# Next block's products ahead of the decays, transposes moved later in the units, x of Wo loaded two tiles ahead

## The diff under test

In `walk_state` the next block's transposes, low-rank product and first K products stand ahead of the transposed decays of the block's first tile, and norms are regrouped. In the units the transposes of the next block's x (`turned`) move from behind the first Q product to behind the last K product; at the last head the low-rank product comes ahead of A; the transposes of the gated output move to the last tiles of a unit. The end of the first block's last unit moves into the G products of the next block. In Wo the load of x runs two tiles ahead, not one. No operation is added or left out.

```diff
--- before.py
+++ after.py
@@ -272,12 +272,14 @@
     for b in (3, 2, 1, 0):
         n, m = b - 1, b - 2
         for i in range(PTILES[b]):
-            E.p_ET(b, i)
             if i == 0 and b:
                 for k in range(PTILES[n]):
                     E.p_T(n, k)
+            if i:
+                E.p_ET(b, i)
             E.p_K(b, i, 0)
-            E.p_mul(b, i, 0)
+            if i:
+                E.p_mul(b, i, 0)
             if b and i == 0:
                 E.p_gk(n)
             elif b and i < 3:
@@ -285,17 +287,22 @@
                 E.p_L1(n, 4 * i - 1)
                 E.p_scan(n, 2 * i - 2)
             E.p_K(b, i, 1)
-            E.p_mul(b, i, 1)
             if b and i < 2:
                 E.p_L1(n, 4 * i)
                 E.p_L1(n, 4 * i + 1)
+            if i == 0:
+                E.p_ET(b, 0)
+                E.p_mul(b, 0, 0)
+            E.p_mul(b, i, 1)
             if b and i in (1, 2):
                 E.p_scan(n, 2 * i - 1)
             if m >= 0:
-                if 1 <= i <= PTILES[m]:
-                    E.p_nm(PBASE[m] + i - 1)
-                if i < PTILES[m]:
-                    E.p_st(PBASE[m] + i)
+                for k in ((), (0,), (1, 2), (3,))[i]:
+                    if k < PTILES[m]:
+                        E.p_nm(PBASE[m] + k)
+                for k in ((0,), (1, 2), (3,), ())[i]:
+                    if k < PTILES[m]:
+                        E.p_st(PBASE[m] + k)
             elif b == 0:
                 if i:
                     E.m_nm(BASE[1])
@@ -304,8 +311,6 @@
                 E.p_M(0, ((b + 1, 2 * i - 2), (b + 1, 2 * i - 1)), b == NB - 2 and i == 1, False)
             elif b == 0:
                 E.p_M(0, ((1, 2 * i), (1, 2 * i + 1)), False, False)
-        if m >= 0 and PTILES[m] == 4:
-            E.p_nm(PBASE[m] + 3)
         if b == 1:
             E.m_load(BASE[1])
             E.m_load(BASE[1] + 1)
@@ -358,8 +363,6 @@
     for h in range(H):
         walk_unit(E, 0, h)
     walk_G(E, 1)
-    E.end(H - 1)
-    E.out(H - 1)
     walk_OT(E, H - 1)
 
 
@@ -398,6 +401,9 @@
         if 2 <= g < 2 + n:
             for j in range((g - 2) * m // n, (g - 1) * m // n):
                 gla_piece(E, u, j)
+        if b == 1 and E.flag1 and g == 5:
+            E.end(u)
+            E.out(u)
     E.g_marked(b)
 
 
@@ -438,12 +444,10 @@
     u, ns = 4 * b + h, sides(b, h)
     m = 1 + TILES[b] if h else 0
     if h == 3 and u + 1 < NU:
-        if j == 0:
-            E.A(u - 1)
-        elif j <= ns:
-            side(E, b, h, j - 1)
+        if j < ns:
+            side(E, b, h, j)
         else:
-            E.C(u - 1, j - 1 - ns)
+            gla_piece(E, u - 1, j - ns)
     elif j < m:
         gla_piece(E, u - 1, j)
     else:
@@ -469,7 +473,7 @@
         else:
             E.K(u, g - 2)
         E.scatter()
-        if g == 0:
+        if g == 3:
             turned(E, b, h)
         for j in range(g * m // 4, (g + 1) * m // 4):
             piece(E, b, h, j)
@@ -491,8 +495,8 @@
                 E.scan(u + 1, i)
             if i == min(2, nt - 1):
                 E.gates_b(u + 1)
-        if o is not None and i < TILES[o // 4] // 2:
-            E.OT(o, i)
+        if o is not None and i >= nt - TILES[o // 4] // 2:
+            E.OT(o, i - nt + TILES[o // 4] // 2)
     if o is not None:
         E.put(o)
     if h:
@@ -525,6 +529,8 @@
         q = g // 2
         if g % 2 == 0:
             E.wo_head(q)
+        if g == 4:
+            E.wo_load(4)
         E.wo_half(q, g % 2)
         if g < 2:
             E.OT(u - 1, g)
@@ -550,8 +556,8 @@
         if q == 10:
             E.fit()
         E.wo_head(q)
-        if q + 1 < NT:
-            E.wo_load(q + 1)
+        if q + 2 < NT:
+            E.wo_load(q + 2)
         if 3 <= q < 7:
             E.load_e(0, 4 * q - 12, 4 * q - 8)
         elif 7 <= q < 11:
```

## The program it belongs to

```python
xn = layernorm(x)                                   # x: 4 x 4096 x 1024, LN without weights
# gated linear attention, 4 heads, key 256 and value 512 wide per head
q, k, v = xn @ Wq, xn @ Wk, xn @ Wv
g = log_sigmoid(xn @ Wgk1 @ Wgk2 + bgk2) / 16       # Wgk1 is 1024 x 16: the low-rank product
for each chunk of tokens:                           # b = running sum of g inside the chunk
    qg, kd = q * exp(b) / 16, k * exp(-b)
    o = tril(qg @ kd.T) @ v + qg @ S
    S = exp(b_last) * S + (k * exp(b_last - b)).T @ v
attn = (rmsnorm(o) * rms_w * silu(xn @ Wg)) @ Wo
# mixture of 4 experts, 2 per token
w, idx = softmax(top2(xn @ gate_W + gate_b))
y_e = layernorm(relu(layernorm(xn @ W1[e] + b1[e]) * g1[e] + be1[e]) @ W2[e] + b2[e]) * g2[e] + be2[e]
out = x + attn + xn + sum_e w[e] * y_e              # over the two experts of the token
```

## Baseline

| | |
|---|---|
| time, median of 3 runs | 1173.2 us (1172.15 to 1279.97) |
| profiled execution | 1173.43 us, slowest core's span 1171.9 us |
| spans of cores 0 to 7 | 1171.9, 1161.3, 1164.9, 1160.5, 1165.0, 1161.1, 1166.6, 1161.6 us |
| TensorE matmul busy, core 0 | 1015.0 us (87%) |
| VectorE, ScalarE, GpSimd busy | 659.1 (56%), 566.0 (48%), 206.6 us (18%) |
| chain that ended last, by engine | TensorE 56%, issue 14%, VectorE 11%, DMA 9%, ScalarE 6% |

### Its profile

The page is one execution under the profiler, slowest core; times in us unless marked ns, Lnnn a source line. Parts: engine busy times, 40 slices in busy tenths (PEclk is TensorE's granted clock), DMA queues, the critical chain, the costliest instruction groups (busy, mean ns, idle before and its releaser), DMA issues.

```text
span 1171.9 us, 20679 instructions; the slowest of 8 cores (1160.5 to 1171.9 us)
## 1 busy us (share of the span) xinstructions
PE 1015.0 (87%) x5569; PEld 501.7 (43%) x5678; DVE 659.1 (56%) x1342; ACT 566.0 (48%) x1157; POOL 206.6 (18%) x236
## 2 busy tenths in 40 slices
PE   3889978788989988998899989688999999989982
PEld 1344435444444444443444434334444444444441
DVE  4048855543667357843796311125777777757762
ACT  4354545444554455544343211206666666757762
POOL 6000001010110010001042420101222322222311
PEclk9899998799999998999999999899999999989996
DMA  9990005340352363318434899826654454444444
GB/s 208 206 231 4 37 20 137 63 102 24 100 126 73 73 122 77 90 55 150 76 107 163 243 345 333 286 81 154 130 97 83 81 93 98 82 82 82 82 60 69
DMA packets 52262, 138.42 MB, mean 118 GB/s; under 512 B 6784, under 2 KB 19120, under 8 KB 51600
## 3 DMA queue, kind: packets, MB, share of 16 engines
q0 software_dynamic: 32560, 85.05, 37.7%
q10 hardware_dynamic: 11808, 26.22, 6.8%
q1 hardware_dynamic: 7776, 25.69, 6.3%
HBM read 129.38 MB, written 61.71 MB: 163 GB/s over the span
## 4 chain that ended last, share of the span: by engine, by line
PE 56%; issue 14%; DVE 11%; DMA 9%; ACT 6%; DVEq 1%; ACTq 1%; POOLq 0%; POOL 0%; SPq 0%
PE pb L1163 11%; PE pb L1211 9%; PE pb L1335 9%; PE pb L1298 7%; DMA out<-s_y,s_list 6%; PE pb L1182 5%; PE pb L1197 4%; PE pb L1249 3%; PE pb L1256 2%; ACT s_z L1729 2%; DMA s_xr<-x_tm 2%; DVE s_xgT L2274 2%; PE pb L1095 1%; PE pb L1238 1%; DVE s_bn L1749 1%
## 5 line engine op out<-in xcount | busy, mean ns | idle before, releaser
L1335 PE MATMUL pb<-s_we,s_xgT 128*128 x586 | 143.9, 389 | 33.8 <-DVE s_rf L1756 24.2
L1375 PE MATMUL pb<-s_we,s_hT 128*128 x623 | 148.3, 381 | 0.0
L1211 PE MATMUL pb<-s_wv,s_xnT 128*128 128x512 bf16 x561 | 140.6, 395 | 3.9 <-ACT s_L L1566 0.8
L1298 PE MATMUL pb<-s_wo,s_ogl 128*128 128x512 bf16 x563 | 133.6, 389 | 7.6 <-DVE s_xr L2229 5.6
L1163 PE MATMUL pb<-s_wg,s_xnT 128*128 128x512 bf16 x562 | 131.6, 389 | 7.7 <-ACT s_silu L1599 6.9
L2028 DVE SCALAR_TENSOR_TENSOR s_W<-s_W,s_eb,pb 128x512 bf16<-128x512 bf16 x144 | 101.0, 742 | 41.9 <-PE pb L1256 40.8
L1712 ACT ACTIVATE s_hT<-pb,s_gbs 128x128 bf16<-128x128 bf16 x312 | 116.4, 458 | 5.7 <-PE pb L1362 5.7
L1335 PEld LDWEIGHTS pb<-s_we,s_xgT 128*128 128x128 bf16 x624 | 61.9, 99 | 114.9 <-issue 54.9
L2542 POOL DMA_INDIRECT out<-s_y,s_list x39 | 61.8, 1584 | 256.6 <-DVE s_rf L1756 239.1
L1729 ACT ACTIVATE s_z<-pb,s_rf 128x512 bf16<-128x512 f32 x78 | 56.4, 773 | 99.2 <-DVE s_rf L1756 99.2
L1163 PEld LDWEIGHTS pb<-s_wg,s_xnT 128*128 128x128 bf16 x576 | 56.9, 100 | 77.0 <-issue 13.7
(11 more groups left out here) (198 smaller groups left out, 1465.1 us busy)
## 6 DMA issues: line engine op xcount, KB each, us to landing
wb_d<-W POOLq DMA_DIRECT2D x32, 512.0 KB, 8.4
s_we<-wb_d ACTq DMA_DIRECT2D x64, 256.0 KB, 7.4
s_xr<-x_tm ACTq DMA_DIRECT2D x18, 512.0 KB, 5.1
out<-s_xr SPq DMA_DIRECT2D x18, 512.0 KB, 4.7
s_ogl<-og_d SPq DMA_DIRECT2D x16, 512.0 KB
s_x<-x_tm POOLq DMA_DIRECT2D x12, 512.0 KB, 5.5
og_d<-s_ogT POOLq DMA_DIRECT2D x12, 512.0 KB
s_wg<-Wg POOLq DMA_DIRECT2D x4, 1024.0 KB, 25.0
```

The costliest lines, as they stand in the source:

```text
L1211: t = e.matmul(out=bk[bi], lhsT=s_xnT[(b + 1) % 2][:, dc, i * 128:(i + 1) * 128], rhs=s_wv[:, h, dc, :], start=(dc == 0), stop=(dc == NDC ...
L1298: e.matmul(out=bk[bi], lhsT=s_ogl[par][:, vc // 4, c * 4 + vc % 4, :], rhs=s_wo[:, vc, dm * 512:(dm + 1) * 512], start=(vc == 0), stop=False)
L1335: t = e.matmul(out=bk[bi], lhsT=s_xgT[s % 4][:, dc, :], rhs=slots.window(("w", s, hf), s_we[0][dc], 512), start=(dc == 0), stop=(dc == NDC ...
L1375: e.matmul(out=bk[bi], lhsT=s_hT[s % 2][:, dc, :], rhs=slots.window(("w", s, hf), s_we[1][dc], 512), start=(dc == 0), stop=False)
```

## Timing with the edit

Change in run time: -1.2%.

The changed kernel takes 1157.8 us (median of 4 runs, 1156.93 to 1161.95) against 1172.7 us: ratio 0.9884, 95% interval 0.9852 to 0.9916. So it is 1.2% faster, and the cores that set the end have changed sides. Single runs fall into a slower state (one of the kernel before, at 1279.97 us), and ratios and averages over cores leave such runs out.

The account below looks back on a forecast made before the run. The even cores were taken to set the end, with TensorE the bound on core 0. Savings of 23 us, less about 4 us of new waits, gave about 19 us and so 1154 us, range 1144 to 1166.

Parts of the forecast that it names:

- The state branch of the odd cores: Odd cores, transposes, low-rank and K products ahead of the decays: counts only if an odd core ends later than an even one.
- The later transposes of the next block's x: Core 0, three products later: of the 15.7 us wait for ScalarE's normalised tile, 10 us counted as saved.
- the foreseen wait for banks: Core 0, moved transposes of x: they need accumulators VectorE must free, for which TensorE already waits 4.7 us.
- The seam after the first block: Core 0, transposes of the gated output: their longer wait for VectorE's scaling, 4.1 us, counted as 4 us saved.
- The 4.5 us that the transposes of the gated output wait behind the gates' bank: Core 0: this wait behind the gates' accumulator only passes to the next V product, so no saving.
- The low-rank product a piece earlier: Core 0, last head: the gates wait 5.0 us for the low-rank product; 4 us counted as saved.
- A second tile of lead for x of Wo: Core 0, Wo: it waits 5.6 us for x, which the added lead should cover; 5 us counted as saved.
- About 4 us were to come back as new waits: Core 0: TensorE runs closer behind VectorE and ScalarE, so about 4 us of the savings return.
- The strongest way to the other side: Removed waits were VectorE's and ScalarE's catch-up slack, accumulators held longer, x still queued: about 1177 us; no separate chance given.

## Looking back

### Why the time was right though its sum was not

The forecast was 1154 us, 19 us less than before, and 1157.8 us were measured, inside the range of 1144 to 1166. But the forecast took the even cores to set the end and to gain 19 us. They gained 28.1 us (core 0: 1171.9 to 1143.8; 26.9 by averages over runs), and odd cores, late by the state branch, set the end. One miss hid the other, so that the time came out so close is in part luck.

The kernel became faster above all by one move, the transposes of the next block's x behind the last K product of a unit instead of the first Q product. With the state branch in its old order the kernel took 1151.0 us, and with these transposes moved back as well 1162.9: that is 11.9 of the 22.9 us between 1151.0 and the 1173.9 us of the kernel before in the same runs. The other 11.0 us belong to the other moves together; how they divide is not shown.

The main cause that the outcome stopped at 1.2% is in the odd cores' state branch: the change puts the transposes of a block's first tile of decays behind that tile's K products, right ahead of those of the second tile. Both use one PSUM bank, which ScalarE frees by a copy, and the copy stands in ScalarE's queue behind the exponentials and the logarithm of the low-rank product. On core 1 TensorE waited 12.7 us there, against 3.7 before, and the state branch grew from 196.4 to 209.7 us. With only this move undone and all else as changed the branch took 195.0 us and the kernel 1148.2 us (ratio 0.9776 against 0.9884 for the whole change); with the whole order of the branch undone it took 1151.0; with the new order alone in the kernel before it took 1.4% more than before. So about 1% of the time, some 10 us, was lost there of a possible 2.2%.

The Trainium skill, "PSUM — Partial Sum Buffer", section "Engine vs sequencer instructions", says that ScalarE's queue is strictly first in, first out. The trace agrees: the transposes that the copy waited for were done at 103.05 us, and it started at 104.89, behind two exponentials and a logarithm of the low-rank product.

Point by point:
- The state branch of the odd cores was to count only if it made an odd core later than an even one. The condition was right and is what happened, but it had no price. The even cores' own expected gain of 19 us would have taken them to 1152.9 us, below the odd core's 1161.3, so the odd core's path had to be summed as well: it is the failed step. The new order lengthened the branch by 13.3 us on core 1. The lead of 10.6 us over the odd core was also that of one execution: over seven other runs of the kernel before it was 3.6 us on average.
- The later transposes of the next block's x were to save 10 us of their 15.7 us wait. Mis-sized: with the state branch in its old order, undoing this move made the even cores end 12.8 us later. By core 0's waits it gave less than 10: the transposes' wait fell from 15.7 to 1.4 us, and this 1.4 is all that came of the foreseen wait for banks at the transposes, but the second K product's wait for VectorE rose from 2.3 to 10.1. That leaves 6.5 us. TensorE's busy time fell as well, by 8.3 us (1008.9 to 1000.6), as fewer products ran at the lower clock, and the sum had nothing for that.
- The seam after the first block, where the scaling of the last gated output now comes among the next block's G products, was to save 4 us. Mis-sized: the wait for the scaling fell from 4.1 to 0.7 us, but a wait behind it, named only "issue", rose from 2.3 to 4.9, and from the first G product to the first Q product the path went from 30.4 to 28.9 us: 1.5 us.
- The 4.5 us that the transposes of the gated output wait behind the gates' bank were to pass to the next V product. They did, and grew: they fell to zero at the transposes, and the V products' wait for that bank rose from 0.8 to 6.8 us.
- The low-rank product a piece earlier, 4 us: about right in the gates' wait for it, 5.0 to 1.5 us.
- A second tile of lead for x of Wo, 5 us. Core 0 looks like it, as Wo went from 162.7 to 158.2 us, but its wait for x fell only from 5.6 to 2.8, and with the same Wo and the state branch in its old order it was 5.1. On the four even cores the time from the first to the last Wo product fell from 160.8 to 158.4 us on average, so about half of the 5 us is shown.
- About 4 us were to come back as new waits. Waits did come back, but they were not the whole account. The sum took waits alone, while the matmul busy time of blocks 1 to 4 fell by 12.0 us, half of those blocks' 24.3 us gain. Before the change two tiles' transposes in block 2, which waited 3.0 and 2.2 us, were followed by a Q product of 2.48 us for seven matmuls, where the Q product of eight ahead of these waits took 1.89 us.

The Trainium skill, "TensorE: Matmul & The Clock Gate", section "HAM oscillation — how this bites in real kernels", describes a loop whose waits for transfers throw TensorE back to the half clock, so that each stretch behind a wait starts slow. The waits here are for ScalarE, and the clock agrees: block 2 was granted 0.96 of the full 2.4 GHz with the waits and 0.99 without, at 115.56 and 112.36 us busy.

The strongest way to the other side, that VectorE and ScalarE had used the removed waits to catch up and the time would rise to about 1177 us, did not come about on the even cores: their blocks shortened by 24.3 us.

### What to carry to other kernels

When cores run different branches and end within 1% of each other, sum the change for each kind of core: the gain stops where the other kind ends. Filling a wait with work that needs the engine which is being waited for gave little here: 12.1 us of wait at the decays and 5.6 at the next block's transposes became 22.1 us at these transposes, and even without the loss above the branch was only 1.4 us shorter. What is moved behind such a wait must not come to stand right before the next user of its single bank. Waits that are taken from TensorE may be worth more than what is left of them after the new ones (6.5 us here), as the products behind them can come back to the full clock (8.3 us less busy time): read the granted clock of the stretch beside the wait.

### What was not expected of the hardware

- Half of the gain of blocks 1 to 4 on core 0 is busy time (12.0 of 24.3 us) with the same products, by the granted clock (0.86 to 0.91 in block 1, 0.96 to 1.00 in block 3): busy time multiplied by granted clock is nearly the same before and after, 113.5 and 113.9 us in block 3.
- Odd cores of one execution differ in when they get going: with the state branch as before, the first transposed decays came at 50.9 us on core 1 and at 57.8 us on core 3, and core 3 ended 8.6 us later. But a late start is not the whole of a late end: core 7 had them at 54.7 us and ended before core 1, and with the transposes of x moved back as well core 3 had them first of the odd cores, at 50.8 us, and still ended last, at 1161.8. The cause is open.
